# Transposes moved ahead of the pending sums for couples 6 to 11 of a field-interaction kernel

**Profiler page.** One profiled execution on the slowest core, in us unless ns is written; L12 is line 12 of the kernel. 1 busy time (PEld: TensorE's weight loads), 2 busy tenths in 40 slices (PEclk: granted clock), 3 DMA queues, 4 the chain that ended last, 5 costly groups with the idle time before them and its releaser, 6 DMA issues.

```text
span 339.6 us, 8253 instructions
## 1 busy us (share of the span) xinstructions
PE 308.9 (91%) x2828; PEld 197.6 (58%) x2828; DVE 242.3 (71%) x225; ACT 207.0 (61%) x1574; POOL 163.4 (48%) x173
## 2 busy tenths in 40 slices
PE   0149779989999999999999999999999999999997
PEld 0025445646666666665766666665665656577874
DVE  0014446978898899899867879889889988984010
ACT  1000001997998998998411069989999999950011
POOL 5777777777777777777737774000303202000000
PEclk9999999999999999999999999999999999999999
DMA  6512422434344344345324345404236311000000
GB/s 205 225 27 67 116 86 91 154 112 130 91 149 130 117 148 150 88 138 166 94 74 153 91 146 175 156 27 161 90 122 210 106 61 42 2 2 0 0 2 0
DMA packets 14616, 34.83 MB, mean 103 GB/s; under 512 B 4720, under 2 KB 4976, under 8 KB 14576
## 3 DMA queue, kind: packets, MB, share of 16 engines
q1 hardware_dynamic: 8880, 26.96, 23.2%
q0 software_dynamic: 5696, 7.35, 9.2%
HBM read 34.29 MB, written 0.00 MB: 101 GB/s over the span
## 4 chain that ended last, share of the span: by engine, by line
PE 81%; issue 1%; DVE 1%; ACT 1%; DVEq 0%
PE psum L440 38%; PE psum L465 19%; PE psum L452 12%; PE psum L420 3%; PE psum L516 2%; PE psum L508 2%; PE psum L510 2%; PE psum L509 2%; ACT b_prod L343 1%; DVE b_prod L385 1%; PE psum L523 1%; DVE prod L374 1%; PE psum L480 0%; ACT e_pairs L331 0%; DVE z_hi L390 0%
## 5 line engine op out<-in xcount | busy, mean ns | idle before, releaser
L374 DVE TENSOR_TENSOR prod<-psum,e_pairs 128x1024 f32<-128x1024 f32 x152 | 179.6, 1218 | 64.5 <-PE psum L440 64.1
L343 ACT ACTIVATE b_prod<-b_prod 128x64 f32<-128x64 f32 x768 | 184.0, 242 | 16.0 <-DVE b_prod L385 15.5
L440 PE MATMUL psum<-e_pairs,weights 64*128 64x256 f32 x1216 | 155.0, 392 | 6.2 <-ACT e_pairs L331 3.2
L440 PEld LDWEIGHTS psum<-e_pairs,weights 64*128 64x128 f32 x1216 | 116.1, 190 | 51.6 <-issue 37.6
L343 ACT ACTIVATION_READ_ACCUMULATOR b_prod<-b_prod 128x1 f32 x768 | 144.4, 188 | 0.0
L311 POOL DMA_INDIRECT gathered<-in_tbl,ids_sb x128 | 120.8, 944 | 43.1 <-issue 38.4
L465 PE MATMUL psum<-prod,sel_sb 128*32 128x256 f32 x1216 | 77.5, 385 | 4.3 <-DVE prod L374 4.3
L331 ACT COPY e_pairs<-psum 128x256 f32<-128x256 f32 (+1 forms) x27 | 12.7, 470 | 80.5 <-PE psum L420 80.5
L385 DVE TENSOR_TENSOR b_prod<-psum,kept 128x1024 f32<-128x1024 f32 x48 | 58.4, 1216 | 4.3 <-PE psum L452 4.3
L465 PEld LDWEIGHTS psum<-prod,sel_sb 128*32 128x32 f32 x1216 | 34.0, 110 | 44.3 <-DVE prod L374 21.9
L452 PE MATMUL psum<-weights,e_pairs 64*128 64x512 f32 x192 | 50.8, 604 | 0.0
(11 more groups left out here) (26 smaller groups left out, 63.7 us busy)
## 6 DMA issues: line engine op xcount, KB each, us to landing
weights<-in_chunks SPq DMA_DIRECT2D x50, 512.0 KB, 3.3
gathered<-in_tbl,ids_sb POOLq DMA_INDIRECT x128, 2.7
w_raw<-in_w POOLq DMA_DIRECT2D x4, 512.0 KB, 4.6
kept<-in_tbl,ids_sb POOLq DMA_INDIRECT x32, 2.6
w_sb<-in_w SPq DMA_DIRECT2D x1, 512.0 KB, 3.9
ids_sb<-in_idx SPq DMA_DIRECT2D x1, 80.0 KB, 1.9
ident_sb<-in_ident SPq DMA_DIRECT2D x1, 64.0 KB, 2.2
z_cols<-in_dense SPq DMA_DIRECT2D x1, 32.0 KB, 4.1
```

What stands on the lines that cost most here:

```text
L343: last = nc.scalar.activation(part, part, ACT.Copy, accum_out=z_cols[:, bt, col + x:col + x + 1])
L374: nc.vector.tensor_tensor(prod[:, f % PROD_RING].rearrange("q o j b -> q j o b"), u, e, ALU.mult)\
L440: last = nc.tensor.matmul(psum[:, item_bank(n) + o, HALF * j:HALF * (j + 1)], weights[rows, ring, at + P * j:at + P * (j + 1)], e_pairs[ro ...
```

**Old kernel.**

- time, median of 3 runs: 340.53 us (340.18 to 340.56)
- profiled execution, its own time: 341.4 us
- profiled execution, span: 339.6 us
- TensorE matmul busy: 308.9 us (91%)
- VectorE busy: 242.3 us (71%)
- ScalarE busy: 207.0 us (61%)
- GpSimd busy: 163.4 us (48%)
- idle of TensorE in the first 100 us, waiting for gathered rows of the kept couples: 18.1 us
- the same, sums waiting for a VectorE product: 4.3 us
- the same, items waiting for ScalarE's copy: 3.2 us

**Task.**

```python
e = jnp.stack([tbl_0[ids[:, 0]], ..., tbl_39[ids[:, 39]]], axis=1)      # 512, 40, 64
p, q = e[:, rowidx], e[:, colidx]                                      # all i < j
z = jnp.einsum('bie,fie,bif->bi', p, param, q)                         # 512, 780
h = jnp.concatenate([z, dense_ctx], axis=1)
h = jnp.maximum(h @ W_top1 + b_top1, 0.0)
h = jnp.maximum(h @ W_top2 + b_top2, 0.0)
y = h @ W_top3
```

**Patch.** Before, couples 0 to 8 had all pending sums ahead of their transposes, and the transposes of couples 9 to 11 came one item ahead of need, with the sums left as they were. Now couples 0 to 5 are as they were; for couples 6 to 11 the transposes come right before the first item that needs them, followed by all pending sums and then that item.

```diff
-STARVED, EARLY_GROUPS = 9, 12
+STARVED, EARLY_GROUPS = 6, 12
...
-        while groups < len(GROUPS) and group_at(n + 1 if STARVED <= groups < EARLY_GROUPS else n) >= groups:
+        while groups < len(GROUPS) and group_at(n) >= groups:
             if groups < STARVED:
                 steps += [("S", x) for x in sums]
                 sums = []
             steps.append(("T", groups))
+            if STARVED <= groups < EARLY_GROUPS:
+                steps += [("S", x) for x in sums]
+                sums = []
             groups += 1
```

**Outcome.** The edit cost 0.52% of the run time.

The changed kernel takes 342.38 us (341.96 to 342.94, six runs) against 340.54 us (340.18 to 340.80, six runs): 1.8 us slower, ratio 1.0052, 95% interval 1.0041 to 1.0064.

The account below looks back on a forecast made before the run. TensorE was taken to bound the kernel nearly everywhere after 75 us, VectorE and ScalarE close behind, so earlier losses reach the end almost whole. Terms -2.7 + 2.7 + 1.8 gave about 1.8 us lost: 342.1 us, range 340.4 to 343.8.

Parts of the forecast that it names:

- Couples 6 to 8 win 2.7 us: Up to item 15: 0.94 us of transposes, copy and latency hides behind the sums per couple, about 2.7 us of lead.
- Couples 9 to 11 give all of it back: Item 25 at 72.7 us with no sum pending, against 71.75 with two pending (1.0 us): the 2.7 us lead is gone.
- Couple 12's copy, behind item 28's reduction, stalls item 32 by 1.8 us: Transposes move to after item 30; item 32 comes some 10.4 us after item 25, TensorE alone needing 8.6: 1.8 us stall.
- the drain: Couples 9 to 11: the newest item's sum waits 1.2 us for its VectorE product before the next item, while VectorE starves.
- the copy behind a reduction: Couple 9's copy behind item 14's 3.84 us ScalarE reduction, couple 11's still behind item 21's, where it already cost 1.26 us.
- The way to a faster kernel that I had named: ScalarE reduces early, couple 12's copy isn't late, 1.2 us of the first couples' lead survives: 339.3 us; faster given 0.16.

Follow-up runs that it names:

- the first half: Couples 6 to 8 in the new order, couples 9 to 11 and couple 12 as in the kernel before; 339.25 us against 340.75 us.
- late transposes added: Against the kernel with only couples 6 to 8 changed: transposes of couples 9 to 11 right before the first items needing them, sums in old sessions; 340.94 us.
- drains added: Against the changed kernel with couple 12 transposed after item 28: transposes of couples 9 to 11 one item early again, pending sums still emptied first; 340.78 us.
- with both: Against the changed kernel: couple 12's transposes moved back to right after item 28, all sums and reductions in the changed order; 340.86 us.

**Why the prediction was right, and where it was off.**

The kernel became 1.8 us slower (342.38 us against 340.54). I had forecast 342.1 us, from three terms: 2.7 us won at couples 6 to 8, 2.7 us given back at couples 9 to 11, 1.8 us lost at couple 12. On top of 340.53 us, the time of the kernel before as I knew it then, the terms give 342.3 us; for the 0.2 us less I gave no reason. The measured terms are counted from item 6, the last item ahead of the changed steps, with 0.48 us for each sum that one order has still pending and the other has not (three sums took 1.44 us, from 67.56 to 69.00 us in the trace before).

- Couples 6 to 8 win 2.7 us, since transposes, copy and latency hide behind the sums. That step was right: measured 2.64 us at item 15 (14.90 us after item 6, where it was 17.54). The kernel with this half of the change alone took 339.25 us against 340.75.
- Couples 9 to 11 give all of it back. Before, item 25 came 32.09 us after item 6 with two sums pending; after, 32.62 us with none: 0.53 - 0.96 = -0.43, so 0.4 us of the lead was left. So this term was 2.2 us, not 2.7; I had item 25 about 0.4 us too late (at 72.7 us in the clock of the trace before, where 32.62 us after its item 6 is 72.28).
- Couple 12's copy, behind item 28's reduction, stalls item 32 by 1.8 us. Item 32 came 10.12 us after item 25, where it took 8.14 us before: 1.98 us. I had 10.4 us for the changed order and 8.6 us for TensorE alone, both too long (the parts of the 10.4 add up to 10.3), and their difference of 1.8 came out nearly right since both errors went the same way. With the transposes of couple 12 alone put back to item 28 the changed kernel took 340.86 us, 1.5 us less; with them alone made late, the kernel before took 343.3 us against 340.75.
- From item 32 to the copy of the second block another 0.25 us went (1.80 in all, less the 1.55 at item 32); no term of mine stands for it and no run separates it. About 0.2 us comes back behind that copy.

I had told couples 9 to 11 as two costs side by side, the drain (TensorE waits for the newest product, VectorE then starves) and the copy behind a reduction. That was the step that failed, though the sum hid it: a term 0.5 us too large stood beside one 0.2 us too small and 0.25 us without a term, so that the total came so close is in part luck. TensorE waited 0.49 and 0.93 us for the newest product at couples 9 and 10 of the changed kernel and not at all at couple 11, not 1.2 us at each. And the two costs are not side by side: added alone to the kernel with the first half, the drains cost 1.90 us between the two marks (item 6 and the copy of the second block of sums), the late transposes 1.90 us, and both 2.03 us. Taking away only one of them gains next to nothing. What joins them is the chain to item 25: in every kernel profiled couple 11's copy comes straight behind item 21's reduction, 3.84 us long, and item 25 starts 4.2 to 4.3 us after that reduction does, having waited 1.2 to 1.3 us for the copy. Only the start of the reduction moves: 25.97 us after item 6 with the first half alone, 27.88 with late transposes added, 28.25 with drains added, 28.37 with both. The drains hold it back through item 21's product, for which ScalarE waits 1.4 us; the late transposes hold it back in ScalarE's own order, where couple 10's copy and item 18's reduction stand right ahead of it. Either is enough, and the second adds little. In the kernels with drains 0.6 us of the loss shows only behind item 25, where TensorE has no wait for it in the trace; what causes it is open.

The way to a faster kernel that I had named, ScalarE done early with its reductions so that couple 12's copy isn't late, did not come about: ScalarE stood idle 2.06 us before item 28's reduction, but then the reduction stood ahead of the copy.

The Trainium skill, page "PSUM — Partial Sum Buffer", section "Engine vs sequencer instructions", says that "ScalarE/VectorE/GpSimdE queues are strict FIFO". The trace agrees: couple 12's transposes began at 78.58 us and took 0.44 us, yet the copy began at 80.94, when the reduction listed ahead of it was done.

The main cause, then: the change is two changes. One hides the transposes of couples 6 to 8 and by itself gains 1.5 us (339.25 us). The other, for couples 9 to 11, took 345.09 us by itself, against 340.75, and on top of the first costs 58.44 - 54.76 = 3.68 us between item 6 and the copy of the second block of sums: 2.03 us by drained sums and late transposes, which both delay item 21's reduction and with it item 25, and 1.65 us because emptying the sums shifts the next sessions, and with them couple 12's transposes, from item 28 to item 30, behind a reduction of 3.84 us on ScalarE.

**What to carry to other kernels.**

Where pending work has to be emptied before a stage anyway, start the stage's transposes and copy first, so that they run behind it: that gave 2.64 us over three couples here. Once the engines overlap, don't empty it: pending work is what keeps TensorE busy while a product or a copy is on its way. When one list orders all engines, follow a moved step through the queue of each: a copy of 0.4 us that slipped behind a reduction of 3.84 us cost 1.65 to 2.08 us here. And look at what the moved steps trigger further on; here 1.65 of the 3.68 us lost sat at a couple that the diff doesn't touch.

**What the runs showed of the hardware.**

Identical steps at the start take a different time from one profiled execution to the next. The 24 matmuls of items 1 to 3, which begin at 26.3 us in both traces, took 5.49 us before and 4.16 us after; in the runs of the experiments 4.96 to 5.49 us; 24 such matmuls later take 2.86 us. Of these 1.33 us, 1.01 us is left at item 6, and it must be taken out before two spans are compared.

The rate of the early matmuls is about half of the later one: eight take 2.08 us at 20.63 us, and 1.13 us from 57 us on, while the profile gives a granted clock of 1.00 both for 20 to 22 us and for 57 to 60 us. The Trainium skill, page "TensorE: Matmul & The Clock Gate", section "What's actually happening", names two levels of the engine's clock, 1.2 and 2.4 GHz. A granted clock of 1.00 is the upper one, in both stretches. No record here shows a change between them, so why the early matmuls run at about half the rate stays open.
